# First key and query rows read in two halves, second scores one place later in a fused attention and expert kernel

## What was changed

The rows of sequence 0 are read in eight DMAs instead of four: for each half of the head pairs, the queries by SyncE's queue and the keys by ScalarE's. TensorE waits for the first half at place 0 and for the second at place 6. SyncE now waits until both halves have landed before it loads x of sequence 3 and writes the pieces of sequence 1. The warming matmuls ahead of stage 0 go from 14 to 22. LAG goes from 3 to 4; the values of the second half and the transpositions of the outputs move one place later, and the values of the first half, which stood at place 11 and at place 0 of the next stage, now stand at places 0 and 1.

```diff
-V1_SLOTS = (4, 5)
+V0_SLOTS, V1_SLOTS = (0, 1), (5, 6)
-OT_SLOTS = (6, 7)
+OT_SLOTS = (7, 8)
-RES_SLOTS = (7, 8)
+RES_SLOTS = (8, 9)
-LAG = 3
+LAG = 4
+RELOADS = [b // 2 if b % 2 else max(b // 2 - 1, 0) for b in range(NB)]
...
+        first_rows = [sem(f"first_rows{u}") for u in range(2)]
...
+        def half_rows(eng, a, par, u):
+
+            rows, half = slice(64 * par, 64 * par + SPREAD[a] * HD), slice(4 * u, 4 * u + 4)
+            dst = qT[rows, 0, par, half, :] if a == 0 else kT[rows, 0, half, :]
+            eng.dma_start(dst, pieces_d[0, a, 0:SPREAD[a], par, :, 4 * T * u:4 * T * (u + 1)]).then_inc(first_rows[u], 16)
...
             def write_pieces(b):
                 for par in range(2):
-                    at_least(sp, qk_rows[par][b % 2], (48, 16)[par] * (b // 2))
+                    at_least(sp, qk_rows[par][b % 2], (48, 16)[par] * RELOADS[b])
+                if b == 2:
+                    for u in range(2):
+                        sp.wait_ge(first_rows[u], 64)
...
-                    if b == 0:
-                        sp.wait_ge(zeros, 32)
                 else:
                     sp.wait_ge(b_ps, 12 * (b - KB + 1))
-                for a in (1, 0) if b > 0 else (0,):
-                    for par in range(2):
-                        rows_of(sp, b, a, par)
+                if b == 0:
+                    sp.wait_ge(zeros, 32)
+                    for u in range(2):
+                        for par in range(2):
+                            half_rows(sp, 0, par, u)
+                    for u in range(2):
+                        sp.wait_ge(first_rows[u], 64)
+                else:
+                    for a in (1, 0):
+                        for par in range(2):
+                            rows_of(sp, b, a, par)
...
-            def first_rows():
+            def first_keys():
                 act.wait_ge(spread, 96)
                 act.wait_ge(k_ones, 2)
-                for par in range(2):
-                    rows_of(act, 0, 1, par)
+                for u in range(2):
+                    for par in range(2):
+                        half_rows(act, 1, par, u)
...
-                    if k == 0 and has(OT0):
+                    if k == V0_SLOTS[1] + 1 and has(OT0):
                         o_out(s - 2, 0)
...
-                if k < 2:
-                    pe.wait_ge(qk_rows[k][b % 2], (48, 16)[k] * (b // 2 + 1))
+                if b == 0 and c == 0:
+                    pe.wait_ge(first_rows[u], 64)
+                if b > 0 and k < 2:
+                    pe.wait_ge(qk_rows[k][b % 2], (48, 16)[k] * (b // 2 + b % 2))
...
-                        keep_warm(14)
+                        keep_warm(22)
...
-                    if k == 11 and has(NMT):
-                        values(s - 1, 0, 0)
-                    if k == 0 and has(OT0):
-                        values(s - 2, 0, 1)
+                    if k in V0_SLOTS and has(OT0):
+                        values(s - 2, 0, k - V0_SLOTS[0])
...
-            values(LATE + 1, 0, 1)
+            for par in range(2):
+                values(LATE + 1, 0, par)
```

More of the change, by code:

```diff
@@ L542, in _ @@
                         if s == -1:
-                            first_rows()
+                            first_keys()
                     if k == VOUT_SLOT and has(V):
```

## The computation

```python
x = L0_attn_x                                   # (8, 256, 256)
x = _layernorm(x + _L0_attn_ref(x, Wq, Wk, Wv)) # attention on the first 128 columns
x = _layernorm(x + _L0_ffn_ref(x, ...))         # router over 16 experts, top-k tokens for each expert
x = _layernorm(x + _L1_attn_ref(x, W, b))       # gated linear recurrence
x = _layernorm(x + _L1_ffn_ref(x, ...))         # 8 experts, the best 2 of each token, and a shared one

# _L0_attn_ref, for each of the 16 heads
q, k, v = xs @ wq.T, xs @ wk.T, xs @ wv.T       # head size 8
wei = softmax(where(causal, q @ k.T * 8 ** -0.5, -inf))
out = wei @ v
```

## Baseline

| | |
|---|---|
| profiled execution | 432.58 us, span 430.6 us |
| TensorE matmul busy | 367.3 us (85%), 2697 instructions |
| VectorE busy | 295.0 us (69%) |
| ScalarE busy | 199.6 us (46%) |
| GpSimd busy | 199.8 us (46%) |
| mean granted TensorE clock | 0.955 of full speed |
| TensorE waiting for the first key rows | 7.2 us, once |
| TensorE waiting for the rows of the maxima | 6.2 us, 8 times |

### Its profile

One profiled execution on the slowest core, in us unless ns is written; L12 is line 12 of the kernel. 1 busy time (PEld: TensorE's weight loads), 2 busy tenths in 40 slices (PEclk: granted clock), 3 DMA queues, 4 the chain that ended last, 5 costly groups with the idle time before them and its releaser, 6 DMA issues. The chain is left out here.

```text
span 430.6 us, 7830 instructions
## 1 busy us (share of the span) xinstructions
PE 367.3 (85%) x2697; PEld 287.3 (67%) x2697; DVE 295.0 (69%) x837; ACT 199.6 (46%) x434; POOL 199.8 (46%) x305
## 2 busy tenths in 40 slices
PE   5468899999898687663898979999999999999991
PEld 2245567676575454432687758888898889888881
DVE  4249887988866535888997866684668784467443
ACT  2103656666655673763356334445343362333331
POOL 9720242642432442775233244464546573356551
PEclk9959999999999999998699889999999999799997
DMA  4635563463563000000000031120123123021301
GB/s 118 173 119 150 170 198 112 126 191 92 170 175 102 4 2 1 0 3 0 1 2 1 3 121 38 38 73 17 36 80 88 31 69 104 2 75 49 123 1 49
DMA packets 30262, 31.26 MB, mean 73 GB/s; under 512 B 3568, under 2 KB 23408, under 8 KB 30224
## 3 DMA queue, kind: packets, MB, share of 16 engines
q1 hardware_dynamic: 28380, 29.74, 23.2%
q10 hardware_dynamic: 1844, 1.04, 0.9%
HBM read 21.99 MB, written 8.59 MB: 71 GB/s over the span
## 5 line engine op out<-in xcount | busy, mean ns | idle before, releaser
L616 DVE TENSOR_REDUCE mx<-abank 128x2 f32<-128x512 f32 (+1 forms) x96 | 64.3, 685 | 30.2 <-PE abank L760 29.5
L394 POOL TENSOR_SCALAR_AFFINE_SELECT probs<-probs 128x1024 f32<-128x1024 f32 x32 | 34.9, 1092 | 72.5 <-ACT probs L492 72.5
L492 ACT ACTIVATE probs<-bbank 128x512 f32<-128x512 f32 x96 | 55.2, 604 | 25.7 <-PE bbank L774 24.7
L1267 POOL TENSOR_TENSOR act_lo<-act_in,act_hi 128x256 fp32r<-128x256 f32 x72 | 52.9, 756 | 27.0 <-ACT act_hi L1378 26.2
L1703 PE MATMUL mm<-hT_hi,w_hi 128*128 128x512 f32 x144 | 59.5, 413 | 2.1 <-DVE uw L1626 1.9
L1703 PE MATMUL mm<-hT_hi,w_lo 128*128 128x512 f32 x144 | 58.0, 403 | 0.0
L1703 PE MATMUL mm<-hT_lo,w_hi 128*128 128x512 f32 x144 | 58.0, 403 | 0.0
L1273 POOL TENSOR_TENSOR act_in<-half,uw 128x256 f32<-128x256 f32 x32 | 31.1, 973 | 55.6 <-DVE uw L1626 55.6
L1610 DVE SCALAR_TENSOR_TENSOR half<-half,mm 128x512 f32<-128x512 f32 x36 | 24.7, 685 | 38.2 <-ACT half L1383 38.1
L1378 ACT CAST act_hi<-act_in 128x256 fp32r<-128x256 f32 x72 | 27.7, 405 | 43.8 <-DVE act_in L1629 38.1
L1703 PE MATMUL dn<-w_hi,act_hi 128*128 128x256 f32 x144 | 41.1, 286 | 2.2 <-POOL act_lo L1267 2.2
(11 more groups left out here) (247 smaller groups left out, 813.7 us busy)
## 6 DMA issues: line engine op xcount, KB each, us to landing
wb<-shares SPq DMA_DIRECT2D x32, 256.0 KB, 3.3
qT<-pieces SPq DMA_DIRECT2D x16, 224.0 KB
pieces<-piece SPq DMA_DIRECT2D x15, 192.0 KB, 5.2
kT<-pieces SPq DMA_DIRECT2D x14, 192.0 KB
x<-in_L_attn_x SPq DMA_DIRECT2D x8, 256.0 KB, 5.6
out<-x SPq DMA_DIRECT2D x8, 256.0 KB, 3.0
pieces<-piece SPq DMA_DIRECT2D x15, 128.0 KB, 4.1
w<-in_L_ffn_w_down SPq DMA_DIRECT2D x1, 1024.0 KB, 6.5
```

Of the source, the lines that this page charges most:

```text
L394: pool.affine_select(out=part, in_=part, compare_op=ALU.is_ge, fill=0.0, base=0, pattern=[[0, 8], [1, P]], channel_multiplier=-1).then_inc ...
L492: act.activation(probs[:, u, k % 6, :], bbank[n % 3][:, :], ACT.Exp, scale=SCALE).then_inc(b_exp, 1)
L616: dve.tensor_reduce(mx[:, t, par, pairs[0]:pairs[-1] + 1], abank[n % 2][:, :].rearrange("p (h s) -> p h s", h=len(pairs)), AX.X, ALU.max). ...
L1267: pool.tensor_tensor(act_lo[:, j % 2, at].bitcast(F32R), act_in[:, j % 2, at], act_hi[:, j % 2, at], ALU.subtract).then_inc(lo_ok, 1)
```

## Forecast, written ahead of the run

TensorE was taken as bound by waiting for rows at the start and by its own work in the middle stages; +1 +1 -3 -0.5 = -1.5 us gave 430.5 us, 8 times in 10 between 425.0 and 435.5.

## Measured

Slower: a run takes 5.5% more time than it did.

The kernel after the change takes 453.81 us, the median of 4 runs (451.92 to 457.38), beside 431.25 us before; the ratio is 1.055, with a 95% interval of 1.051 to 1.060. The forecast was 430.5 us. The profiled execution took 452.38 us, with a span of 450.6 us and a mean granted clock of 0.929 instead of 0.955. Ratios are formed from the runs within 1.5% of the fastest of each kernel, which leaves out two of the four runs of the lag and the places alone and no other.

What follows compares the result with a forecast made beforehand.

Steps and rivals of the forecast that it cites:

- 3.5 us back in the middle and last stages: Middle and last stages: a place more between maxima and second scores gives back 3 us, plus 0.5 us in the last stage.
- the wait for the maxima's rows: Middle stages: TensorE waits 6.2 us in 8 waits; a place more covers most of it, 3 us counted back.
- 0.5 us more in the last stage: Last stage: its longest wait, 1.4 us, gives back 0.5 us.
- a wait ahead of stage 1: Start: stage 0 begins some 4.7 us earlier, but stage 1 waits for sequence 1's rows until about 37.2: +1 us, not -5.
- the term for the clock: Start: a lowered clock after the wait ahead of stage 1 costs about +1 us.
- the landing of the halves: Start: the first half of the first rows lands near 19.5 us, both halves near 22.
- the estimate of 6.5: Start: from sequence 1's first piece write issue to the read of its rows, 6.5 us alone, against 10.15 before.
- the forecast 28.5 us: Start: the read of sequence 1's rows goes out near 28.5 us, against 26.75 before.

## Afterwards

### Why the prediction was wrong

The forecast was a gain of 1.5 us, and the kernel became 5.5% slower (interval 5.1 to 6.0%), 453.8 us instead of 431.25.

**Main cause.** In the changed kernel two chains of other engines reach TensorE too late in the long middle stages of attention. It waits 1.8 us in each for GpSimd's cut (which zeroes what lies past the diagonal) ahead of the second half's values, and 1.24 to 1.46 us for VectorE's row maxima at the head of the stage. At full clock these stages last 19.0 us instead of 16.2 to 16.4. With the lag and the moved places alone, and the start as before, the kernel is already 3.4% slower (2.4 to 4.4%), with the same 1.8 us of wait for the cut.

**The wait for the cut: ScalarE's order.** The greater lag moved the last exponentials of the older sequence by one place, but ScalarE's other work stayed where it was or came nearer. So the normalisation, a copy of outputs and a copy of values stand ahead of these exponentials. In the changed kernel their scores were ready at 115.37 us and ScalarE took them up at 117.07; the cut and the values followed. Reordering ScalarE alone, in the changed kernel, brought 453.8 to 444.5 us (the ratio to the kernel before from 1.055 to 1.025). The reverse shows it too: the kernel before, with its lag of three and only the normalisation and the value copy put ahead of the last exponentials, took 437.9 us (ratio 1.019), and TensorE waited 1.21 us for the cut there.

The Trainium skill, Perfetto Trace Analysis, section Tensor Engine Instruction (MATMUL, LD_WEIGHTS), says that ScalarE, VectorE and GpSimd take their instructions strictly in order. The trace agrees: exponentials whose scores were ready at 115.37 us began at 117.07, behind the three pieces of work ahead of them, which began at 115.35, 116.34 and 116.81.

**The wait for the maxima: the first half's values.** The values of the first half were taken from place 11 and put to places 0 and 1. TensorE then came to the end of place 11 while VectorE was still at the maxima, and waited 1.24 to 1.46 us at the head of a stage. Putting these values back, which also took the output copy out of ScalarE's way, brought the changed kernel to 440.9 us (ratio 1.017). The wait at the head of a stage was gone, and that for the last cut fell to 0.79 us in the stage looked at. This is the larger gain of the two. They overlap, as both move the output copy behind or away from the last exponentials, so they cannot be added. In both, the middle stages that last 19.0 us in the changed kernel take 17.4 to 17.7.

**The step that failed: 3.5 us back in the middle and last stages.** The prediction took the wait for the maxima's rows, 6.2 us in 8, as a loss of which a place more of lag would give back 3 us, and 0.5 us more in the last stage. The wait did go. But the same TensorE queue has a second chain, from last scores through exponentials and cut to the values, which ended just when TensorE got there: in the kernel before the cut ended at 102.85 us and the values began at 102.90. In that stage the chain had neither a wait to show nor slack, and the prediction put nothing on it, nor on the moved values. The gain became a wait for the cut, and then more: stages of 19.0 instead of 16.2 to 16.4 us. Even the best order tried, lag four with the old start, the first half's values in their old places and the normalisation behind the exponentials, took 434.9 us beside 429.9 (ratio 1.011), with waits of 0.2 to 0.7 us for the cut and the normalisation and up to 1.2 us for maxima in a stage. So no order tried here made a gain of the greater lag.

**The start: right in direction, too small.** The prediction said that the earlier first rows would end as a wait ahead of stage 1, and put 2 us on it, 1 us for the later stage and 1 us for the clock. Stage 1 started 2.2 us later, near 38.4 instead of 36.20. From there to the first send of maxima it took 3.2 us instead of 2.1, at a granted clock of 0.50 instead of 1.00 and with 0.45 us of wait for the rest of the rows, so the term for the clock was about right. The start of the change alone took 435.7 us (ratio 1.008). The step with the wrong size is the landing of the halves: forecast for 19.5 and about 22 us, TensorE started at 21.32 and SyncE went on at 23.68. Alone the reads flowed at no more than about 180 GB/s, where reads, writes and loads together had reached 361, and their packets were half as large as before; halves and hold were only tried together, so what each did is not shown. From the first piece write on, the chain took 6.2 us to the read of the next rows, against the estimate of 6.5, so that this read went out at 30.35 instead of the forecast 28.5 us mainly because the writes had begun late.

**What the sum lacked: the clock in the middle stages.** The sum had a lowered clock behind the wait at the start only. In the changed kernel the granted clock fell to 1.2 GHz in the stage from 70 to 92 us, after TensorE had been busy 1.99 of 3.5 us around one of the new waits:

```profile
70.00:76.50 6.50, 5.82 (x56) 4.25 (x56) 6.19 (x15) 4.46 (x10) 1.05 (x3) 1.00 0.09 18
76.50:80.00 3.50, 1.99 (x26) 1.66 (x27) 1.03 (x2) 1.26 (x3) 2.39 (x2) 0.90 0.62 206
80.00:86.00 6.00, 6.00 (x40) 4.08 (x40) 1.72 (x5) 1.78 (x3) 0.00 (x0) 0.50 0.90 272
```

These are times of a stretch, its length, busy time of TensorE, weight load, VectorE, ScalarE and GpSimd, then granted clock, DMA share and GB/s. That stage took 22.35 us, the next 19.03: 3.3 us more. With ScalarE reordered or the first half's values put back, the stages in this stretch ran at the full clock, so a part of both gains is the clock's.

**What stays open.** The lag and the moved places alone cost 3.4% (2.4 to 4.4%) in the two shorter of their four runs and 4.4% by the median of all four; the start alone costs 0.8%. Together that is 4.2 or 5.2% against 5.5%. The intervals, and the clock that fell in one stage and not in the others with the same wait, leave room for the rest; no run separates it. What the lag costs with the first half's values in their old places, ScalarE's order as in the change and the old start was not run. By the 1.7% and 0.8% above it would be about 0.9%, an estimate; the best order tried still lost 1.1%, with stages of 16.9 to 17.35 us, and its remaining waits were not taken apart.

### What to carry to other kernels

Before a wait is counted as a gain, look at the next wait in the same queue: a chain that ends just in time shows no idle time, and it takes over as soon as the first wait is gone. When a software pipeline gets one place longer, every engine's list of places has to be gone through, since side work at fixed places then stands ahead of what was moved, as ScalarE's did here for 1.7 us; and work taken from a place may have covered another engine there, as the first half's values did. And holding back other DMAs for urgent ones did not pay here: alone they flowed at half the rate that all had reached together.

### What was not expected of the hardware

Reading the first rows in halves without other traffic hardly shortened the whole: the first half let TensorE go 6.9 us after the issue, but TensorE got the first whole rows 9.9 us after the issue before, and both halves had landed 9.2 us after it (14.47 to 23.68), at 0.87 MB in the stretch from 14 to 24 us instead of 1.69 MB. And a wait of 1.8 us in a stage that TensorE otherwise filled was followed by about 6 us at half the clock in one stage, while waits as long in the two next stages were not. With the lag and the places alone, two of the three stages with this wait ran partly at half the clock.
